# A decoder layer on one core: GpSimd's receptance mixing multiplies by mu and then by 1.0

## The edit

The scalar operation on GpSimd, which had one multiply and no second operation, gets a second multiply by the constant 1.0. Everything else is kept: the tile, the number of instructions, the signals and all orders.

```diff
                 for c in range(DC):
-                    ins = pool.tensor_scalar(mix_r[:, c, :], mix_r[:, c, :], mu_sb[:, 0, c:c + 1], None, ALU.mult)
+                    ins = pool.tensor_scalar(mix_r[:, c, :], mix_r[:, c, :], mu_sb[:, 0, c:c + 1], 1.0, ALU.mult, ALU.mult)
                 ins.then_inc(mixr_scaled, 1)
```

## The computation

```python
x_prev = jnp.concatenate([jnp.zeros((B, 1, C)), x[:, :-1, :]], axis=1)
xr = mu_r * x + (1.0 - mu_r) * x_prev
xk = mu_k * x + (1.0 - mu_k) * x_prev
r = sigmoid(xr @ W_r.T)
k_act = square(relu(xk @ W_k.T))
out = r * (k_act @ W_v.T)
```

## The kernel as it stood

| what | value |
|---|---|
| median of 3 runs (lowest to highest) | 439.36 us (439.32 to 439.68) |
| span of the profiled execution | 437.1 us |
| TensorE matmul (PE) busy | 423.9 us, 97% |
| VectorE (DVE) busy | 367.5 us, 84% |
| ScalarE (ACT) busy | 303.0 us, 69% |
| GpSimd (POOL) busy | 154.4 us, 35%, 199 instructions |
| chain that ended last, by engine | PE 75%, DVE 9%, ACT 7%, issue 7%, POOL 1%, DMA 1% |

### Profiler output for the unedited kernel

How to read it: one execution, slowest core, us unless ns; L and a number is a source line. 1 busy time by engine, 2 the same in 40 slices (tenths; PEclk the granted TensorE clock), 3 DMA queues, 4 the chain that set the end, 5 groups by cost and what they waited for, 6 DMA issues and landing times.

```text
span 437.1 us, 8223 instructions
## 1 busy us (share of the span) xinstructions
PE 423.9 (97%) x2732; PEld 272.7 (62%) x2732; DVE 367.5 (84%) x668; ACT 303.0 (69%) x766; POOL 154.4 (35%) x199
## 2 busy tenths in 40 slices
PE   8999999999999999999999999999999999989897
PEld 6755463566456766566655875566566765467776
DVE  5798777989999887688989898689998989768875
ACT  3868987776796673767788576765788675717642
POOL 2263211118241732208252535107631252453510
PEclk9999999999999999999999999999999999999999
DMA  8679004508200005533203001841101200000001
GB/s 286 226 247 328 18 0 147 191 0 276 85 29 1 1 12 183 190 118 105 71 26 120 2 2 49 288 166 55 46 1 49 73 1 1 1 24 2 1 26 48
DMA packets 22593, 38.23 MB, mean 87 GB/s; under 512 B 2840, under 2 KB 7704, under 8 KB 22296
## 3 DMA queue, kind: packets, MB, share of 16 engines
q1 hardware_dynamic: 22552, 37.71, 25.7%
HBM read 23.02 MB, written 14.68 MB: 86 GB/s over the span
## 4 chain that ended last, share of the span: by engine, by line
PE 75%; DVE 9%; ACT 7%; issue 7%; POOL 1%; DMA 1%; ACTq 0%; DVEq 0%; POOLq 0%
PE av_bank L929 24%; PE s_pair L915 8%; PE m_bank L860 7%; PE m_bank L864 6%; DVE nmax L1460 3%; PE m_bank L1082 3%; ACT e_sb L1222 3%; PE m_bank L1172 3%; PE m_bank L1147 2%; PE m_bank L1094 2%; PE m_bank L989 2%; PE m_bank L1007 2%; PE m_bank L949 2%; PE m_bank L1111 1%; PE m_bank L964 1%
## 5 line engine op out<-in xcount | busy, mean ns | idle before, releaser
L1222 ACT ACTIVATE e_sb<-s_pair,nmax 128x512 f32<-128x512 f32 x256 | 173.9, 690 | 63.8 <-DVE nmax L1460 63.6
L1460 DVE TENSOR_REDUCE nmax<-s_pair 128x2 f32<-128x1024 f32 x128 | 153.2, 1214 | 22.4 <-PE s_pair L915 21.8
L929 PE MATMUL av_bank<-e_sb,v_sb 128*64 128x512 f32 x512 | 119.4, 601 | 1.3 <-DVE ot_lo L1472 0.7
L1765 POOL TENSOR_TENSOR v_sb<-v_sb,rsum 128x256 f32<-128x256 f32 x64 | 40.1, 629 | 153.7 <-DVE rsum L1468 153.6
L929 PEld LDWEIGHTS av_bank<-e_sb,v_sb 128*64 128x64 f32 x512 | 33.1, 136 | 61.3 <-issue 54.9
L915 PE MATMUL s_pair<-q_st,k_st 64*128 64x512 f32 x256 | 53.6, 464 | 1.1 <-ACT e_sb L1222 1.0
L1222 ACT ACTIVATION_READ_ACCUMULATOR e_sb<-s_pair,nmax 128x1 f32 x256 | 52.8, 206 | 0.0
L915 PEld LDWEIGHTS s_pair<-q_st,k_st 64*128 64x128 f32 x256 | 22.0, 184 | 36.9 <-ACT e_sb L1222 19.6
L860 PE MATMUL m_bank<-wo_hi,ot_hi 128*128 128x256 f32 x128 | 36.4, 290 | 0.0
L1774 POOL TENSOR_TENSOR rstd<-veps,power 128x2 f32<-128x2 f32 x24 | 17.1, 712 | 51.9 <-DVE veps L1528 51.9
L864 PE MATMUL m_bank<-wo_lo,ot_hi 128*128 128x256 f32 x128 | 34.9, 278 | 0.0
(11 more groups left out here) (202 smaller groups left out, 812.8 us busy)
## 6 DMA issues: line engine op xcount, KB each, us to landing
q_st<-q_parts SPq DMA_DIRECT2D x31, 256.0 KB, 3.7
k_st<-k_parts SPq DMA_DIRECT2D x31, 256.0 KB, 3.6
k_parts<-qkt_hi SPq DMA_DIRECT2D x7, 512.0 KB, 3.1
k_parts<-qkt_lo SPq DMA_DIRECT2D x7, 512.0 KB, 4.1
q_parts<-qkt_hi SPq DMA_DIRECT2D x8, 256.0 KB, 2.0
q_parts<-qkt_lo SPq DMA_DIRECT2D x8, 256.0 KB, 2.5
out<-x_sb SPq DMA_DIRECT2D x7, 256.0 KB, 2.2
x_sb<-in_x SPq DMA_DIRECT2D x3, 512.0 KB, 5.8
```

What stands on the lines that cost most here:

```text
L929: mm = pe.matmul(av_bank[n % AV_BANKS][64 * par:64 * par + 64, :], v_sb[:, m, 2 * p + par, :], e_sb[:, (4 * q + 2 * i + par) % E_RING, :], ...
L1222: act.activation(e_sb[:, g % E_RING, :], s_pair[k // 2][:, k % 2, :], ACT.Exp, bias=nmax[:, g % 8:g % 8 + 1], accum_out=esum[:, q % 4, k:k ...
L1460: dve.tensor_reduce(nmax[:, at:at + 2], s_pair[i][:, :, :], AX_X, ALU.max, negate=True)\
L1765: pool.tensor_tensor(v_sb[:, m:m + 2, 2 * p:2 * p + 2, :], v_sb[:, m:m + 2, 2 * p:2 * p + 2, :], rsum[:, q % 4, :].rearrange("p (m h) -> p ...
```

## Forecast, written ahead of the run

The prediction took TensorE to bound the kernel where the change acts. Its sum was 12 changed instructions, 0 us on the chain, so it forecast 439.3 us, with a range of 438.7 to 439.9 us.

## On the chip

The edit hardly moved the run time (-0.2%).

| what | before | after |
|---|---|---|
| median | 439.38 us (10 runs) | 438.60 us (10 runs) |
| ratio after / before | | 0.998, 95% interval 0.9972 to 0.9988 |
| profiled execution, span | 437.1 us | 436.4 us |
| GpSimd busy | 154.4 us | 148.5 us |

The median is 0.78 us lower, 0.12 to 0.28% by the interval. The executions of one kernel spread over about 1 us (438.86 to 439.85 before, 438.19 to 439.24 after), more than this gain, so it is read from the medians; one trace shows only where in the kernel time was gained. The order of the instructions is the same on every engine.

The account below looks back on a forecast made before the run.

Parts of the forecast that it names:

- no change as the likeliest: Whole kernel: within 0.2% 86%, faster by over 0.2% 8%, slower by over 0.2% 6%.
- The instruction's new length: GpSimd's mixing multiply, 925 ns: about 574 ns held a little likelier than unchanged, longer least likely; shorter saves 4.2 us of scaling.
- The consumers have slack: Mixing's readers start late: mix_r's first weight load 14.6 us after the first sum, v_sb's matmuls 5.4 us after its scaling.
- 12 changed instructions, 0 us on the chain: Six mixings, two GpSimd instructions each: 0.7 us saved per mixing ahead of the slack is worth nothing at the end.
- TensorE bounds the kernel where the change acts: TensorE busy 97% of the span and 75% of the chain that ended last; GpSimd busy 35%, 1% of it.
- a few tenths of a microsecond from engines that meet at other moments: Whole kernel: a few tenths either way may come from engines meeting at other moments.
- The other side: Second operation doubles the instruction to about 1.85 us; TensorE waits about 0.3 us in each of six mixings, giving 441.2 us.

## Afterwards

### Why the prediction was wrong in its time

It said 439.3 us, within 438.7 to 439.9, and no change as the likeliest. Measured were 438.60 us against 439.38, a ratio of 0.998 (0.9972 to 0.9988), so 0.1 us below the range.

**Main cause.** GpSimd's twelve multiplies fell from 925 to 473 ns, and in one of the six mixings that moved GpSimd's following add, `mix_r + x_prev`, out of the way of one VectorE instruction. Before, the first of four VectorE scalings into `kblk` ran while that add did and took 1.10 us; after, it takes 0.27 us. VectorE goes on through two copies and a reciprocal to `ot_lo`, for which TensorE had been waiting 0.73 us; that wait is gone, and the start of the attention product moved from 364.12 to 363.32 us. The faster multiply in that one mixing alone gave 438.67 us, in the five others alone 439.36. The slow multiply kept, but the add held back until the scalings were done, gave 438.71; the fast multiply kept, but the add made to start with the scalings, gave 439.65.

**The instruction's new length: right in direction, mis-sized.** The prediction took the norm's scalar operation, 574 ns, as the bound and forecast 4.2 us less GpSimd work in all. It is 12 x (925 - 473) = 5.4 us. Two things part 574 from 473. The norm's operation has two values per partition: with two such values the mixing's multiply took 550 ns, against 484 with one and a constant. And 574 is a mean that includes a few long instances, up to 1,007 ns; the median was 556. This term is not why the time was missed, as the sum counted none of it.

**The consumers have slack: right.** It said that the readers of the mixing and of the scaled values start late, and that time saved ahead of that is worth nothing. In the third mixing the value scaling came 0.9 us earlier and its reader did not move. The faster multiply in the five mixings other than the fifth brought no gain that can be measured (ratio 0.9997, 0.9988 to 1.0006).

**The step that failed: "12 changed instructions, 0 us on the chain".** The prediction put the twelve faster multiplies at nothing on the chain, and reasoned that TensorE bounds the kernel where the change acts. In the fifth mixing that was not so: the chain of before ran through VectorE there, and TensorE waited for it. The sum followed only tiles and semaphores: who reads what GpSimd writes. An instruction of another engine that neither reads nor waits for anything of GpSimd's was held up all the same, and was on the chain: the chain of before has a `kblk` piece of 1.10 us where the other three scalings take 0.28 us each. It stood in the trace of before, in the spread of that line (ns least, median, longest):

```profile
L1606 DVE TENSOR_SCALAR kblk<-kf x16: 270/284/1099, 82.5 to 361.9; 32x256 f32<-32x256 f32 x16
```

The prediction had allowed a few tenths of a microsecond from engines that meet at other moments, without looking for a meeting on the chain. The term it needed was 0.83 us (1.10 - 0.27) on VectorE. TensorE's attention product came 0.80 us earlier for it, and the median fell by 0.78 us.

**The hold itself.** The held `kblk` instruction ended 0.14 us after the end of the add (361.28 against 361.14), and with the meeting put back 0.15 us after it (361.97 against 361.82). In both the add had started first. The Trainium skill, page "SBUF — State Buffer", section "Who interferes with whom", says that VectorE and GpSimd share one pair of SBUF ports as an exclusive lock: a one-input VectorE scaling from SBUF to SBUF may take it, and whichever of the two starts first keeps the other out until it is done. The trace agrees here, by the order of the starts and by the 0.14 and 0.15 us. Two closer cases fit it less plainly. After the change the add still ran 0.05 us into the first `kblk` instruction, which took its usual 0.27 us. And with the faster multiply in the fifth mixing alone, a norm scaling on GpSimd that had started 0.11 us ahead of a `kblk` instruction of sequence 1 was itself the longer one (0.66 us instead of 0.55), while that `kblk` took 0.28 us. So starts as close as this do not tell which of the two is held. Which port was held no run here shows; the runs show only that the meeting costs and that parting the two removes the cost.

**The other side.** It named a doubled instruction (1.85 us) and 441.2 us as the way to be slower. The instruction was halved instead, so that was not put to the test.

### What to carry to other kernels

Before calling a GpSimd or VectorE instruction free because its readers are late, look at the other of the two engines: a line whose longest instance is several times its median, at the time of an instruction of the first, may be a meeting, and if it lies on the chain its excess is the most that parting the two can give back. A wait that delays the off-path instruction past the critical one can be worth as much as a faster instruction (438.71 against 438.67 us here). A saving in one place of six was the whole measurable gain here, and a small shift of the same add was enough to give it back (439.65 us).

### What the runs showed of the hardware

GpSimd's scalar operation on a 128x256 float32 tile takes about half the time when it has a second operation: 473 ns with a multiply by 1.0 behind it against 925 ns alone, 474 ns with an added 0.0, 859 ns alone with a constant. The runs do not show why.

At the `kblk` scalings of sequence 1, VectorE also meets a norm scaling on GpSimd, which takes 0.55 us otherwise, and either side can be the one that is held. Before the change, `kblk` started 0.04 us ahead, and the norm scaling took 0.80 us:

```profile
168.17 0.27 DVE L1606 TENSOR_SCALAR kblk<-kf 32x256 f32<-32x256 f32 x1
168.21 0.80 POOL L718 TENSOR_SCALAR xn<-x_sb,nmean,rstd 128x256 f32<-128x256 f32 x1
```

After the change, the norm scaling started 0.14 us ahead and took its 0.55 us, and the first `kblk` instruction took 0.55 us instead of 0.27:

```profile
168.06 0.55 POOL L718 TENSOR_SCALAR xn<-x_sb,nmean,rstd 128x256 f32<-128x256 f32 x1
168.20 0.55 DVE L1606 TENSOR_SCALAR kblk<-kf 32x256 f32<-32x256 f32 x1
```

The four `kblk` instructions together took 1.28 us before and 1.45 us after, and it cost nothing: TensorE's starts in the two traces, each counted from the first norm statistics, differ by the same 0.03 us all the way from 150 to 200 us. A meeting has a price only where it lies on the chain.

VectorE's instructions took longer in another place too, before and after alike. On VectorE's timeline of the kernel before, two `mix_k` instructions took 2.10 us together, where they take 0.88 us in the fifth mixing:

```profile
296.82 2.10 DVE L1685 SCALAR_TENSOR_TENSOR mix_k<-mix_r,mu_sb,xt 128x256 f32<-128x256 f32 x2
```

GpSimd ran a two-tensor add in that time, and its own scalings just before it were long too (1.54 us for two, against 1.09 in the third mixing):

```profile
295.67 1.54 POOL L718 TENSOR_SCALAR xn<-x_sb,nmean,rstd 128x256 f32<-128x256 f32 x2
297.30 1.34 POOL L1783 TENSOR_TENSOR x_sb<-x_sb,fcb 128x512 f32<-128x512 f32 x1
```

The change left these as they were (longest `mix_k` 1.52 us before, 1.51 us after). Whether parting them would gain anything was not tried.
